# Three single-pass products with split operands in place of one float32 product, in a vision-transformer layer

## The chip, the cores and the metric

The kernel runs on one core of one Trainium2 chip. The metric is the device time of one execution in microseconds (us), median over runs. A change of less than 0.2% (about 4 us here) can't be told from none.

The core has five engines with instruction streams of their own: TensorE (PE, matrix products; its weight loads stand in the profile as PEld), VectorE (DVE), ScalarE (ACT), GpSimd (POOL) and SyncE (SP, which here only issues DMAs). Each works through its stream in order and meets the others through semaphores.

## The reference, cut to what matters

64 images of 224x224 are cut into 196 patches, embedded into 256 features, and get a class token, so 197 tokens. Then one attention layer and one feed-forward layer follow, each with a residual.

```python
h = patches @ W.T + b                                    # 64 x 196 x 256, then the class token ahead
# attention on the normalised h
q, k, v = silu(x @ Wq.T), silu(x @ Wk.T), silu(x @ Wv.T)
scores = (q/(|q|+eps)) . (k/(|k|+eps)) * |q| * sq * |k| * sk      # 16 heads of 16 features
out = softmax(where(causal, scores, -inf)) @ v
h = h + out @ Wo.T
# feed forward on the normalised h
y = square(relu(x @ W_fc.T)) @ W_proj.T                  # 256 -> 1024 -> 256
mem = 0
for _ in range(5):                                       # spikes counted over five steps
    mem = 0.9*mem + y - (mem > 1);  spikes += (mem_new > 1)
h = h + spikes / 5
```

The last step compares y with thresholds. Here all products other than those inside attention are therefore kept at float32 accuracy, and the scores are built from three bf16 parts of q and k.

## The kernel before

Two images make a pair (394 tokens); there are 32 pairs. Features stand on the 128 partitions and tokens along the free axis for most tiles. For one pair the steps are: `embed_mm` (12 float32 products of 392 columns), `turn1` (transposes to token rows), `stats1`, `rstd1`, `apply1` (layer norm), `back1` (transposes back), `back1_out` (copy to `lnT`), `qk_mm` (four chunks of 128 features, `c`, of two products each), `tanh_qk` and `silu_qk` (2*silu as (1+tanh)*x in `s2`), `square` (into `sq`), `norm_mm` (sums of squares per head as float32r products), `over_norm` and `gate` on POOL, `g_mm`, `q_hat`, the three bf16 parts of q and k, `restack` (DMAs into the layout for the scores), `v_mm` and the parts of v, `score`, `smax` (row maxima), `max_rows`, `st`, `exp`, `p1`, `p2`, `pv` (32 heads' worth, `n`), `o`, `o_div`, `ot`, `wo_mm`, `residual`, `turn2`, layer norm 2, `back2`, `back2_out` (to `l2T`), `ffn1_mm` (eight chunks `f` of two products), `relu`, `square_relu` (POOL), `ffn2_mm` (16 products), `spikes` (12 DVE steps into `cn`), `store`.

The pairs are software-pipelined. A table STEPS_AT (lines 98 to 179) gives every step of every kind a place on a scale where a pair has length SLOTS = 32. `order()` (line 182) folds the places into one round and gives each step a lag in pairs, and every engine issues its own steps of each round in that order (`run`). In a round PE thus works on the attention of one pair, on the feed-forward part of a pair that is two behind, and on the embedding and q, k, v of the pairs that are one or two ahead. Lines 193 to 230 deal the eight PSUM banks to the uses: three banks D for the dense products, two S for scores, two T for the transposed scores, one O. A step that fills a bank waits until the bank's former user has freed it.

A float32 matrix product is issued as two records of PE in the trace, a float32r or bf16 product as one. Each record has its weight load (LDWEIGHTS, PEld).

The lines to look for: L424 embedding, L456 transposes back, L466 q and k, L474 V, L483 norms, L491 g, L502/L504 scores, L523 to L527 transposed scores, L543 to L548 pv, L566 wo, L575 FFN1, L586 FFN2 (all PE); L625 the two copies out of the transposes back, L637 square, L695/L698 exponentials (ACT); L765 silu, L782 q_hat, L796/L800 maxima, L811 p2, L829 residual (DVE); L923 the third part of q and k, L938 square of relu (POOL).

## Time and profile before

| | us |
|---|---|
| median of 3 runs | 2212.36 (2211.37 to 2214.17) |
| the profiled execution | 2213.25 |
| its span, first to last instruction | 2211.3 |
| PE busy | 2110.7 (95%) |
| DVE busy | 1735.3 (78%) |
| ACT busy | 1456.2 (66%) |
| POOL busy | 1032.0 (47%) |
| mean granted TensorE clock | 0.975 of full speed |

Busy times are unions over an engine's instructions. A matmul's record lasts longer than its share of the array, since the records of consecutive matmuls overlap. What one costs PE in a stream is therefore read from start to start, not from its duration. The rest of this document calls that its spacing. A row of the timeline gives the start, the duration of the merged rows, the engine, the line, and the number of instructions merged (x4); the spacing in it is the distance to the start of the next PE row divided by that number.

### The profile page before, as it was taken

The page shows a single profiled execution, that of the slowest core. Times are in us where ns is not written, and L with a number is a line of the kernel's source. Part 1 is how long each engine was busy: PE and PEld are TensorE (multiplying, and loading weights), DVE is VectorE, ACT ScalarE, POOL GpSimd, SP SyncE. Part 2 cuts the span into 40 slices and gives each one's busy share as a digit, 9 for nine tenths or more (in the row PEclk, how much of TensorE's full clock was granted, in tenths as well). Part 3 has the DMA queues.
Part 4 walks back from the last instruction along what each step waited for, and adds up shares of the span by engine and source line. Part 5 has one row for each costly group of instructions (what it writes and reads, how often), then busy time and mean ns, then how long its engine had stood idle before and what let it go on. Part 6 is the DMA issues. An engine that isn't in the chain of part 4 may idle for free.

```text
span 2211.3 us, 52649 instructions
## 1 busy us (share of the span) xinstructions
PE 2110.7 (95%) x17280; PEld 1435.7 (65%) x17280; DVE 1735.3 (78%) x7228; ACT 1456.2 (66%) x4001; POOL 1032.0 (47%) x2372
## 2 busy tenths in 40 slices
PE   4789999999999999999999999999999999999886
PEld 2456666666666666666666666666666666666663
DVE  4577888887888888888888788888788888878863
ACT  2467766667766667776666777666777666677651
POOL 1335454445445445545444554544554544455421
PEclk8789999999999999999999999999999999999998
DMA  3212222112222112222211222220222221121100
GB/s 129 78 57 68 75 76 69 37 57 64 75 75 75 52 41 68 67 75 76 75 34 54 64 75 75 75 65 27 68 67 75 75 76 36 51 64 53 53 9 15
DMA packets 73598, 138.26 MB, mean 63 GB/s; under 512 B 14064, under 2 KB 64368, under 8 KB 68976
## 3 DMA queue, kind: packets, MB, share of 16 engines
q1 hardware_dynamic: 73328, 134.89, 20.4%
q8 instruction: 141, 2.31, 0.4%
q14 instruction: 129, 1.06, 0.2%
HBM read 43.26 MB, written 12.91 MB: 25 GB/s over the span
## 4 chain that ended last, share of the span: by engine, by line
PE 88%; DVE 5%; ACT 2%; issue 1%; DMA 1%; POOL 1%; SPq 0%; ACTq 0%; DVEq 0%
PE bankD L586 16%; PE bankD L575 13%; PE bankD L424 12%; PE bankD L466 8%; PE bankD L474 5%; PE bankD L566 4%; PE bankT L527 4%; PE bankT L525 4%; PE bankS L504 4%; PE bankD L491 2%; PE bankD L434 2%; PE bankD L456 2%; PE bankS L502 2%; PE bankT L523 2%; PE bankO L543 1%; DVE p L811 1%
## 5 line engine op out<-in xcount | busy, mean ns | idle before, releaser
L695 ACT ACTIVATE p<-bankT 128x266 f16<-128x266 f32 x1024 | 398.5, 389 | 466.1 <-PE bankT L527 252.0
L811 DVE TENSOR_TENSOR p<-bankT,p 128x266 f16<-128x266 f32 x1024 | 428.0, 426 | 205.4 <-ACT bankT L698 202.2
L800 DVE CUSTOM_DVE_ANT_0 bankS<-bankS,rowmask 128x197 f32<-128x197 f32 x1024 | 409.3, 400 | 0.0
L698 ACT ACTIVATE bankT<-bankT 128x266 f32<-128x266 f32 x1024 | 386.9, 385 | 0.0
L575 PE MATMUL bankD<-l2T,wfc 128*128 128x394 f32 x1024 | 383.8, 503 | 1.0 <-issue 0.6
L586 PE MATMUL bankD<-hs,wproj 128*128 128x394 f32 x1024 | 382.2, 503 | 0.0
L796 DVE CUSTOM_DVE_ANT_0 bankS<-bankS,rowmask 69x69 f32<-69x69 f32 x1024 | 238.7, 233 | 93.4 <-PE bankS L504 86.9
L938 POOL TENSOR_TENSOR hs<-rr 128x394 f32<-128x394 f32 x256 | 215.5, 842 | 205.3 <-ACT rr L711 205.3
L932 POOL TENSOR_TENSOR ot<-o,rd 128x128 f32<-128x128 f32 x256 | 109.9, 434 | 412.0 <-DVE rd L823 409.4
L424 PE MATMUL bankD<-x_sb,wtok 128*128 128x392 f32 x768 | 283.5, 500 | 8.7 <-DMA btok<-b_tok 8.7
L527 PE MATMUL bankT<-keymask,eyeb 128*128 128x197 bf16 x1024 | 258.5, 252 | 0.0
L525 PE MATMUL bankT<-qst,kst 99*128 99x197 bf16 x1024 | 256.1, 250 | 0.0
L504 PE MATMUL bankS<-kst,qst 96*128 96x197 bf16 x1024 | 241.1, 252 | 0.0
L586 PEld LDWEIGHTS bankD<-hs,wproj 128*128 128x128 f32 x1024 | 180.2, 190 | 88.3
L575 PEld LDWEIGHTS bankD<-l2T,wfc 128*128 128x128 f32 x1024 | 179.9, 193 | 87.5 <-issue 4.1
L523 PE MATMUL bankT<-qst,kst 99*128 99x69 bf16 x1024 | 201.5, 197 | 12.0 <-DVE p L811 6.1
L502 PE MATMUL bankS<-kst,qst 96*128 96x69 bf16 x1024 | 193.5, 198 | 10.9 <-DVE mx L800 8.7
L543 PE MATMUL bankO<-vst,p 128*128 128x51 bf16 x1024 | 189.7, 189 | 8.5 <-DVE p L811 7.7
L466 PE MATMUL bankD<-lnT,wqk 128*128 128x394 f32 x512 | 196.8, 518 | 0.8 <-issue 0.8
L424 PEld LDWEIGHTS bankD<-x_sb,wtok 128*128 128x128 f32 x768 | 138.3, 193 | 77.8 <-DMA btok<-b_tok 8.7
L547 PE MATMUL bankO<-vst,p 69*128 69x51 bf16 x1024 | 187.7, 187 | 0.0
L544 PE MATMUL bankO<-vst,p 128*128 128x51 bf16 x1024 | 186.1, 185 | 0.0
(109 smaller groups left out, 5515.2 us busy)
## 6 DMA issues: line engine op xcount, KB each, us to landing
qst<-part SPq DMA_DIRECT2D x192, 197.0 KB, 3.3
kst<-part SPq DMA_DIRECT2D x192, 197.0 KB, 3.0
x_sb<-x_t SPq DMA_DIRECT2D x32, 1176.0 KB, 5.5
out_t<-cn SPq DMA_DIRECT2D x32, 394.0 KB, 2.8
qst<-mp SPq DMA_DIRECT2D x192, 6.2 KB, 2.0
wfc<-w_fc SPq DMA_DIRECT2D x1, 1024.0 KB, 8.8
wproj<-w_proj SPq DMA_DIRECT2D x1, 1024.0 KB, 10.8
wtok<-w_tok SPq DMA_DIRECT2D x1, 768.0 KB, 4.5
```

The costliest lines, as they stand in the source:

```text
L424: mm = pe.matmul(psum_of("embed", m, p)[:, 0:2 * PATCHES], wtok[:, k, m * P:(m + 1) * P], x_sb[:, k, :], start=(k == 0), stop=(k == KC - 1))
L466: mm = pe.matmul(psum_of("qk", c, p)[:, 0:T2], wqk[:, k, c * P:(c + 1) * P], lnT[:, k, :], start=(k == 0), stop=(k == DC - 1))
L504: pe.matmul(s[:, TAIL:PCOLS], qst[b][0:KROWS, at, q0 + TAIL:q0 + TOK], kst[b][0:KROWS, k0:k0 + TOK], start=True, stop=True).then_inc(full_ ...
L523: pe.matmul(t[:, 0:TAIL], kst[b][:, k0 + P:k0 + 2 * P], qst[b][:, at, q0 + P:q0 + TOK], start=True, stop=False, skip_group_check=True)
L525: pe.matmul(t[:, TAIL:PCOLS], kst[b][:, k0:k0 + P], qst[b][:, at, q0:q0 + TOK], start=False, stop=False, skip_group_check=True)
L527: pe.matmul(t[:, 0:TOK], eyeb[:, :], keymask[:, :], start=False, stop=True, skip_group_check=True).then_inc(full_of("st", n, p), 1)
L575: mm = pe.matmul(psum_of("ffn1", f, p)[:, 0:T2], wfc[:, k, f * P:(f + 1) * P], l2T[:, k, :], start=(k == 0), stop=(k == DC - 1))
L586: mm = pe.matmul(psum_of("ffn2", m, p)[:, 0:T2], wproj[:, f, m * P:(m + 1) * P], hs[:, f, :], start=(f == 0), stop=(f == FC - 1))
L695: act.activation(p1[:, n % 2, 0:PCOLS], psum_of("st", n, p)[:, 0:PCOLS], ACT.Exp)
L698: act.activation(psum_of("st", n, p)[:, 0:PCOLS], psum_of("st", n, p)[:, 0:PCOLS], ACT.Exp).then_inc(s_p1, 1)
L800: dve.tensor_tensor_reduce(out=tail, in0=tail, in1=rowmask[:, TAIL:PCOLS], scale=1.0, scalar=2 * NEG, op0=ALU.add, op1=ALU.max, accum_out= ...
L811: dve.tensor_tensor(p2[:, n % 2, 0:PCOLS], psum_of("st", n, p)[:, 0:PCOLS], p1[:, n % 2, 0:PCOLS], ALU.subtract).then_inc(free_of("st", n, ...
```

## The change

- **Products.** Each float32 product of FFN1, of q and k and of V becomes three float32r products that accumulate in the same bank: upper half of the weights times upper half of the activations, upper weights times lower activations, lower weights times upper activations. The upper half is the value as float32r holds it, the lower half is the rest. In V the activations are the stationary operand, as before.
- **Splitting the activations.** `back1_out` and `back2_out` (ACT) now write the upper halves `lnH`, `l2H`. New steps `back1_rest` and `back2_rest` (DVE, two each per pair) subtract them from the PSUM bank into `lnL`, `l2L` and free the bank. `qk_mm` and `ffn1_mm` wait for those.
- **Splitting the weights.** Once, at the start: `split_proj` on DVE for q, k and V (their DMAs land in `tv` and `ot`), `split_w` on POOL for FFN1 (landing in `hs`).
- **Space.** `s2` and `v2` go: silu writes in place into `th` and `tv`. `sq` has two quarters instead of four. `cn` is the same memory as `rr`. The three small tiles `r2`, `nwr`, `rinv` of `over_norm` have memory of their own.
- **Waits that follow from it.** `norm_mm` has four steps of two products, one for each chunk, and the squares of chunks 2 and 3 wait for the norms of chunks 0 and 1. `relu` of a pair's first two chunks waits for the store of the pair before. The store is issued in an earlier round.
- **Order.** The whole table STEPS_AT is new; the diff below shows only some of its lines.

```diff
-    "back1_out": (-23.146, -22.073),
-    "qk_mm": (-21.877, -21.320, -20.366, -18.819),
+    "back1_out": (-22.245, -22.230),
+    "back1_rest": (-22.703, -22.407),
+    "split_proj": (-42.890, -39.647),
+    "qk_mm": (-22.376, -20.660, -20.002, -18.990),
...
-        "back1": ("D", [("back1_mm", m, "back1_out", m) for m in range(2)]),
+        "back1": ("D", [("back1_mm", m, "back1_rest", m) for m in range(2)]),
...
-        "back2": ("D", [("back2_mm", m, "back2_out", m) for m in range(2)]),
+        "back2": ("D", [("back2_mm", m, "back2_rest", m) for m in range(2)]),
...
-        s2 = sb("s2", [P, 4, T2])
-        sq = sb("sq", [P, 4, T2], F32R)
-        r2, nwr, rinv = (th[0:4 * HEADS, j, 0:QCOLS] for j in range(3))
+        sq = sb("sq", [P, 2, T2], F32R)
...
-        v2 = sb("v2", [P, 4, D])
+        r2, nwr, rinv = (sb(name, [4 * HEADS, QCOLS])[:, :] for name in ("r2", "nwr", "rinv"))
...
-        cn = sb("cn", [P, DC, T2])
...
+        cn = rr
...
+        wfcf = hs[:, :, P:P + 256]
+        wqkf = tv[:, :, :].rearrange("p (k a) d -> p k (a d)", k=DC)
+        wvf = ot[:, 0:2, :, :].rearrange("p k h d -> p k (h d)")
...
                 for k in range(DC):
-                    mm = pe.matmul(psum_of("qk", c, p)[:, 0:T2], wqk[:, k, c * P:(c + 1) * P], lnT[:, k, :],
-                                   start=(k == 0), stop=(k == DC - 1))
+                    upper, lower = wqkH[:, k, c * P:(c + 1) * P], wqkL[:, k, c * P:(c + 1) * P]
+                    pe.matmul(y, upper, lnH[:, k, :], start=(k == 0), stop=False)
+                    pe.matmul(y, upper, lnL[:, k, :], start=False, stop=False)
+                    mm = pe.matmul(y, lower, lnH[:, k, :], start=False, stop=(k == DC - 1))
...
                 for k in range(DC):
-                    mm = pe.matmul(psum_of("v", t, p)[0:r, 0:D], lnT[:, k, n0:n0 + r], wv[:, k, :],
-                                   start=(k == 0), stop=(k == DC - 1))
+                    y = psum_of("v", t, p)[0:r, 0:D]
+                    upper, lower = lnH[:, k, n0:n0 + r], lnL[:, k, n0:n0 + r]
+                    pe.matmul(y, upper, wvH[:, k, :], start=(k == 0), stop=False)
+                    pe.matmul(y, upper, wvL[:, k, :], start=False, stop=False)
+                    mm = pe.matmul(y, lower, wvH[:, k, :], start=False, stop=(k == DC - 1))
...
-            def norm(p, b, k):
-                pe.wait_ge(s_sq, 4 * (p + 1))
-                wait_free(pe, "norm", 0, p)
-                for j, x0 in ((0, 0), (1, T2 - QCOLS)):
-                    for c in range(4):
...
+            def norm(p, b, c):
+                pe.wait_ge(s_sq, 4 * p + c + 1)
+                if c == 0:
+                    wait_free(pe, "norm", 0, p)
+                for j, x0, r0 in ((0, 0, 2 * HEADS), (1, T2 - QCOLS, 0)):
+                    mm = pe.matmul(psum_of("norm", 0, p)[0:4 * HEADS, 0:QCOLS], hrows[:, c, r0:r0 + 4 * HEADS],
+                                   sq[:, c % 2, x0:x0 + QCOLS], start=(j == 0 and c == 0), stop=(j == 1 and c == 3))
+                if c < 3:
+                    mm.then_inc(s_nm, 1)
+                else:
+                    mm.then_inc(full_of("norm", 0, p), 1)
...
+                if p == 0:
+                    pe.wait_ge(s_wsplit, 2)
+                y = psum_of("ffn1", f, p)[:, 0:T2]
                 for k in range(DC):
-                    mm = pe.matmul(psum_of("ffn1", f, p)[:, 0:T2], wfc[:, k, f * P:(f + 1) * P], l2T[:, k, :],
-                                   start=(k == 0), stop=(k == DC - 1))
+                    upper, lower = wfcH[:, k, f * P:(f + 1) * P], wfcL[:, k, f * P:(f + 1) * P]
+                    pe.matmul(y, upper, l2H[:, k, :], start=(k == 0), stop=False)
+                    pe.matmul(y, upper, l2L[:, k, :], start=False, stop=False)
+                    mm = pe.matmul(y, lower, l2H[:, k, :], start=False, stop=(k == DC - 1))
...
+            def back1_out(p, b, m):
+                wait_full(act, "back1", m, p)
+                act.activation(lnH[:, m, :], psum_of("back1", m, p)[:, 0:T2], ACT.Copy).then_inc(s_ln, 1)
...
+                else:
+                    act.wait_ge(s_nm, 3 * p + c - 1)
+                act.activation(sq[:, c % 2, :], th[:, c, :], ACT.Square, scale=0.5).then_inc(s_sq, 1)
...
+                if p > 0 and f < 2:
+                    act.wait_ge(s_out, 16 * p)
...
+            def split_proj(p, b, part):
+                if p > 0:
+                    return
+                upper, lower, whole = ((wqkH, wqkL, wqkf), (wvH, wvL, wvf))[part]
+                dve.wait_ge(s_wp, 16 * len(projections))
+                dve.tensor_copy(upper[:, :, :], whole).then_inc(s_psplit, 1)
+                dve.wait_ge(s_psplit, 2 * part + 1)
+                dve.tensor_tensor(lower[:, :, :], whole, upper[:, :, :], ALU.subtract).then_inc(s_psplit, 1)
+
+            def back1_rest(p, b, m):
+                dve.wait_ge(s_ln, 2 * p + m + 1)
+                dve.tensor_tensor(lnL[:, m, :], psum_of("back1", m, p)[:, 0:T2], lnH[:, m, :],
+                                  ALU.subtract).then_inc(free_of("back1", m, p), 1)
...
+            def split_w(p, b, half):
+                if p > 0:
+                    return
```

How the streams change is shown at three places. First PE in a middle round, at the norms. Before, all four chunks of q and k are done, and the eight norm products (L483, `sq`) follow in one piece:

```order
L523 MATMUL bankT<-qst,kst 128x69
L525 MATMUL bankT<-qst,kst 128x197
L527 MATMUL bankT<-keymask,eyeb 128x197
L483 MATMUL bankD<-sq,hrows 64x198 x8
L502 MATMUL bankS<-kst,qst 128x69
L504 MATMUL bankS<-kst,qst 128x197
```

Now one chunk of q and k is six products (L484 to L486), and a quarter of the norms (L507) stands directly behind the third chunk, ahead of the fourth:

```order
L484 MATMUL bankD<-lnH,wqkH 128x394
L485 MATMUL bankD<-lnL,wqkH 128x394
L486 MATMUL bankD<-lnH,wqkL 128x394
L484 MATMUL bankD<-lnH,wqkH 128x394
L485 MATMUL bankD<-lnL,wqkH 128x394
L486 MATMUL bankD<-lnH,wqkL 128x394
L507 MATMUL bankD<-sq,hrows 64x198 x2
L550 MATMUL bankT<-qst,kst 128x69
L552 MATMUL bankT<-qst,kst 128x197
L554 MATMUL bankT<-keymask,eyeb 128x197
```

The norms moved from one place behind the chunks to four places, two of them between products of other kinds that the scores need.

Second, DVE in a middle round, ahead of the first silu of q and k. Before (L796 and L800 are the maxima of a head's scores, L811 is p2):

```order
L811 TENSOR_TENSOR p<-bankT,p 128x266 x3
L796 ISA bankS,mx<-bankS,rowmask 69x69
L796 ISA mx 69x1
L800 ISA bankS,mx<-bankS,rowmask 128x197
L800 ISA mx 128x1
L765 SCALAR_TENSOR_TENSOR s<-th,bankD 128x394
```

Now (L896 is `back1_rest`, L817 the silu):

```order
L896 TENSOR_TENSOR lnL<-bankD,lnH 128x394 x2
L848 ISA bankS,mx<-bankS,rowmask 69x69
L848 ISA mx 69x1
L852 ISA bankS,mx<-bankS,rowmask 128x197
L852 ISA mx 128x1
L863 TENSOR_TENSOR p<-bankT,p 128x266 x2
L817 SCALAR_TENSOR_TENSOR th<-th,bankD 128x394
```

The two subtractions of `back1_rest` stand between the maxima, and what is behind them on DVE waits with them.

Third, POOL at the start of the program, where the first pair's third parts of q and k (L923) are made. Now the split of the FFN1 weights (L1016, L1019) stands ahead of the last of the four:

```order
L981 TENSOR_TENSOR tv<-tv,vst 128x256
L994 TENSOR_TENSOR part<-th,part 128x394 x3
L1016 CAST wfcH<-hs 128x2048
L1019 TENSOR_TENSOR wfcL<-hs,wfcH 128x2048
L994 TENSOR_TENSOR part<-th,part 128x394
L981 TENSOR_TENSOR tv<-tv,vst 69x256
```

Before, the four L923 had no other large instruction of a later stage between them.

## Rows read from the trace of the kernel before

**Rows 1.** The page: busy time of each engine, and the chain's shares
```profile
PE 2110.7 (95%) x17280; PEld 1435.7 (65%) x17280; DVE 1735.3 (78%) x7228; ACT 1456.2 (66%) x4001; POOL 1032.0 (47%) x2372
...
PE 88%; DVE 5%; ACT 2%; issue 1%; DMA 1%; POOL 1%; SPq 0%; ACTq 0%; DVEq 0%
PE bankD L586 16%; PE bankD L575 13%; PE bankD L424 12%; PE bankD L466 8%; PE bankD L474 5%; PE bankD L566 4%; PE bankT L527 4%; PE bankT L525 4%; PE bankS L504 4%; PE bankD L491 2%; PE bankD L434 2%; PE bankD L456 2%; PE bankS L502 2%; PE bankT L523 2%; PE bankO L543 1%; DVE p L811 1%
```

**Rows 2.** Timeline, PE: the norm products of two pairs, ten pairs apart
```profile
601.39 0.96 PE L483 MATMUL bankD<-sq,hrows 128*64 128x198 f32 x8
...
1253.00 0.96 PE L483 MATMUL bankD<-sq,hrows 128*64 128x198 f32 x8
```

**Rows 3.** Busy time in the window of those ten pairs; then clock, DMA
```profile
601.39:1253.00 651.61, 644.52 (x5405) 441.39 (x5401) 535.68 (x2251) 452.63 (x1250) 322.76 (x740) 1.00 0.22 64
```

**Rows 4.** Waits in that window, DVE: us in total, times, longest
```profile
DVE p L811 <- ACT bankT L698: 60.0, 85, 2.1
DVE bankS L796 <- PE bankS L504: 26.4, 50, 0.8
```

**Rows 5.** Timeline, PE: one chunk of FFN1, one of V, with their successors
```profile
1040.49 1.51 PE L575 MATMUL bankD<-l2T,wfc 128*128 128x394 f32 x4
1041.85 0.20 PE L502 MATMUL bankS<-kst,qst 96*128 96x69 bf16 x1
...
1012.24 1.02 PE L474 MATMUL bankD<-wv,lnT 128*69 128x256 f32 x4
1013.10 0.20 PE L502 MATMUL bankS<-kst,qst 96*128 96x69 bf16 x1
```

**Rows 6.** Timeline, PE, then weight loads (PEld): bf16 products, then the norms, float32r
```profile
1057.24 0.25 PE L525 MATMUL bankT<-qst,kst 99*128 99x197 bf16 x1
1057.33 0.25 PE L527 MATMUL bankT<-keymask,eyeb 128*128 128x197 bf16 x1
1057.35 0.96 PE L483 MATMUL bankD<-sq,hrows 128*64 128x198 f32 x8
1058.16 0.21 PE L502 MATMUL bankS<-kst,qst 96*128 96x69 bf16 x1
...
1057.33 0.78 PEld L483 LDWEIGHTS bankD<-sq,hrows 128*64 128x64 f32 x8
```

**Rows 7.** Timeline, PE and weight loads: g, float32r with 128 weight columns
```profile
1008.67 0.46 PE L491 MATMUL bankD<-g_sb,hcols 64*128 64x198 f32 x2
1009.07 0.20 PE L543 MATMUL bankO<-vst,p 128*128 128x51 bf16 x1
...
1008.67 0.29 PEld L491 LDWEIGHTS bankD<-g_sb,hcols 64*128 64x128 f32 x2
```

**Rows 8.** Groups by line and shape, whole trace: count | busy us, mean ns
```profile
L483 PEld LDWEIGHTS bankD<-sq,hrows 128*64 128x64 f32 x256 | 24.8, 135 | 3.5 <-ACT sq L637 3.5
L491 PEld LDWEIGHTS bankD<-g_sb,hcols 64*128 64x128 f32 x256 | 40.0, 197 | 40.2 <-issue 25.4 <-POOL g_sb L905 8.4
L829 DVE TENSOR_TENSOR h<-bankD,hA 128x394 f32<-128x394 f32 x64 | 33.2, 557 | 0.9 <-PE bankD L566 0.9
```

**Rows 9.** Timeline, ACT and PE: the copies of the transposes back, then q and k
```profile
1045.77 0.89 ACT L625 ACTIVATE lnT<-bankD 128x394 f32<-128x394 f32 x2 [0.52 <-PE bankD L456]
...
1046.76 0.90 PE L466 MATMUL bankD<-lnT,wqk 128*128 128x394 f32 x2
```

**Rows 10.** Timeline of the start, DVE, POOL and PE
```profile
18.75 0.68 DVE L744 CAST hcols<-hs 64x1024 fp32r<-64x1024 f32 x1
...
21.68 0.75 DVE L757 BATCH_NORM_STATS2 st<-nt 128x6 f32<-128x256 f32 x2 [1.76 <-ACT nt L614]
...
63.10 0.93 POOL L923 TENSOR_TENSOR part<-th,part 128x394 bf16<-128x394 f32 x1 [3.80 <-ACT part L677]
64.32 0.93 POOL L923 TENSOR_TENSOR part<-th,part 128x394 bf16<-128x394 f32 x1 [0.29 <-ACT part L677]
...
69.89 0.20 PE L502 MATMUL bankS<-kst,qst 96*128 96x69 bf16 x1 [0.95 <-DMA kst<-part]
```

More of the change, by code:

```diff
@@ L177 @@
-    "spikes": (82.480, 83.915, 84.417, 84.466, 84.858, 85.942, 88.581, 89.423, 89.907, 90.183, 90.389, 91.045),
-    "store": (115.928,),
+    "load_x": (-46.283,),
+    "embed_mm": (-35.593, -34.665, -34.057, -32.968, -31.136, -30.944),
+    "embed_out": (-32.203, -30.283),
+    "turn1_mm": (-29.017, -28.804),
+    "turn1_out": (-28.011, -27.851),
+    "stats1": (-27.936, -27.824),
+    "rstd1": (-27.517,),
+    "apply1": (-24.491, -24.162, -23.433, -23.362),
+    "back1_mm": (-23.601, -23.274),
@@ new lines @@
+    "o_div": (31.665, 36.404, 38.974, 39.637, 42.132, 48.001, 50.237, 57.984),
+    "ot_mm": (52.129, 56.100),
+    "ot_out": (51.563, 55.939),
+    "wo_mm": (57.756, 58.311),
+    "residual": (59.543, 59.583),
+    "turn2_mm": (59.911, 61.007),
+    "turn2_out": (60.095, 61.181),
+    "stats2": (60.984, 61.168),
+    "rstd2": (61.836,),
+    "apply2": (64.910, 64.974, 65.006, 65.429),
+    "back2_mm": (66.591, 66.652),
+    "back2_out": (67.300, 67.610),
+    "back2_rest": (66.286, 66.338),
+    "ffn1_mm": (68.157, 68.749, 69.426, 70.577, 70.701, 71.729, 75.476, 78.315),
@@ L179 @@
+    "relu": (68.772, 70.237, 72.151, 72.952, 73.116, 75.072, 76.539, 79.760),
+    "square_relu": (68.729, 69.010, 69.514, 71.779, 73.797, 74.202, 75.434, 80.638),
+    "ffn2_mm": (79.484, 80.890, 82.063, 82.101, 84.680, 84.727, 85.656, 87.274),
+    "spikes": (83.244, 83.456, 83.686, 84.700, 85.738, 85.972, 88.885, 89.025, 89.903, 90.127, 90.671, 90.918),
+    "store": (82.273,),
 }
@@ L570, in ffn1 @@
             def ffn1(p, b, f):
+                if p == 0 and f == 0:
+                    pe.wait_ge(s_w, 16 * len(weights))
                 wait_freed(pe, "back2", 0, p)
@@ L856, in _ @@
                 "stats2": lambda p, b, k: stats(p, k, "turn2", st2, mv2, s_bn2, s_ag2),
-                "spikes": spikes})
+                "split_proj": split_proj, "back1_rest": back1_rest, "back2_rest": back2_rest, "spikes": spikes})
         @block.gpsimd
```

191 lines of the change are left out of this document (99 added, 92 removed), and 30 rows, old and new, of the table STEPS_AT.

## The prediction, made before the changed kernel had run

> **What bounds the kernel now.** I read the page first. PE is busy 2110.7 of 2211.3 us, DVE 1735.3, and the chain that ended last lies on PE for 88% of the span, over twenty lines and most of all on the float32 products [rows 1]. So PE's stream is the bound, and no single wait. The timeline then gives the period: the norms of two pairs that are ten apart start at 601.39 and 1253.00, so one pair takes 65.16 us [rows 2]. In that window PE is busy 644.52 of 651.61 us, DVE 535.68 (53.6 a pair, 82%), ACT 45.3 a pair, POOL 32.3, and the clock is granted in full (1.00, the 2.4 GHz level) [rows 3]. The waits of the window show why DVE is idle for 11.6 us a pair: 6.0 of them are waits of p2 for the second exponential, 2.6 waits of the maxima for a score [rows 4]. PE is full, DVE has 11.6 us a pair to spare, and what takes work from PE shows in the end almost one to one, until DVE's spare time is used up.
>
> **The products.** What a product costs is its spacing. A chunk of FFN1 (two float32 products, four records) takes from 1040.49 to 1041.85, 1.36 us [rows 5]; I take 1.355. A chunk of V takes 1012.24 to 1013.10, 0.86 us [rows 5]. The new operation, a float32r product of 394 columns with 128 weight columns, isn't in the trace. The nearest is the norm product: float32r, 198 columns, 64 weight columns. Its eight weight loads span 0.78 us; less the 0.135 of the last that is seven spacings, 0.092 us each [rows 6, 8]. A column thus takes at most 0.467 ns, so 394 columns take 0.183 us if all of it goes by columns. A bf16 product of 197 columns takes 1057.24 to 1057.33, under 0.09 [rows 6], 0.083 if it is one column for each cycle of 2.4 GHz. If 0.083 of the 0.092 goes by columns and 0.009 is fixed, 394 columns take 0.165 + 0.009 = 0.174. I take 0.174, nearer to two such rows, and keep 0.166 (nothing fixed) and 0.183 as ends.
>
> The loads: 128 weight columns of float32r take (0.29 - 0.19) = 0.10 us from one load to the next, with 0.19 the duration of one [rows 7, 8]. In the norms the first load starts 0.02 ahead of its product and eight loads fit in the time of eight products [rows 6], so a load runs under the product before it. 0.10 is hidden under 0.174. For V the product has 256 columns, 0.107 to 0.120 us, about the length of a load: 0.115.
>
> - q and k, and FFN1: 12 chunks a pair, each 6 x 0.174 = 1.04 for 1.355: -0.31, in all -3.7 (ends -4.3 and -3.1).
> - V: 4 chunks, each 6 x 0.115 = 0.69 for 0.86: -0.7 (ends -0.9 and -0.5).
> - Norms: the same eight products, but in four places. Each place pays an entry and an exit; the whole step now takes 0.81 for eight spacings of 0.092 (0.74), so 0.07 for one entry and exit [rows 6]. Three more, some ahead of a 128-column load: +0.3 (ends +0.1 and +0.5).
>
> PE's stream gets 4.1 us a pair shorter (4.9 to 2.9).
>
> The Trainium skill has a spacing of its own for such products: TensorE: Matmul & The Clock Gate, section Back-to-back issue gap, gives N/2.4 plus 2.5 ns, an estimate of 0.167 us for 394 columns and 0.109 for 256. By it the chunks would save 4.2 and 0.8 us in place of 3.7 and 0.7; the norm row is 0.007 above that formula, which is why it isn't used.
>
> **What is added.** `back1_rest` and `back2_rest` are four DVE instructions a pair that read a bank and a tile of 394 columns, as the residual does: 0.557 us [rows 8], 2.0 to 2.2 a pair. DVE goes to 55.7 a pair, which at a period near 62 is 90%. Its time is hidden by the 11.6 of spare time, which shrinks to 6. If that cover were gone, each of them would be paid in full.
>
> Two of the four stand in a chain that PE waits for. Before, the two copies out of the transposes back ran from 1045.77 to 1046.66, and q and k started at 1046.76, 0.10 behind [rows 9]. PE had just enough other work. Now a subtraction of 0.5 us follows the second copy, PE has the same scores and pv between (the same five head steps), so q and k start 0.5 us later: +0.5. Queued behind q and k on PE are the next transposed scores, for which ACT waits, and then p2 on DVE. `back2_rest` is in the same form, but there PE has two transposes and the maxima's turn in between as well, so 0. If DVE is late with them both cost more.
>
> The new waits on the squares: the third square waits for the first norms, which stand a whole chunk and more earlier on PE; the fourth follows it. I count 0, up to 0.3. In-place silu, `rr` for `cn`, the store in an earlier round: SP then holds back restacks until the spikes are done, and these have most of a round; 0, up to 0.5. The fuller DVE makes small waits of p2 and of the maxima longer: +0.3 (0 to 2). No row shows that; I take a little because the same waits were 8.6 us a pair with 18% spare time and now have to fit in 10%.
>
> Period: 65.16 - 4.1 + 0.5 + 0.3 = 61.9 us, a gain of 3.3.
>
> **Start and end.** I count the gain for 28 pairs (the first three or four intervals wait on chains, not on PE's stream): -92. At the start DVE splits the projection weights: casts and subtractions of 1024 and 512 columns, with 0.68 for a cast of 1024 [rows 10] and 1.0 to 1.4 for the subtraction (0.557 for 394 columns, less its fixed part), 2.9 in all, of which the idle 1.76 ahead of L757 [rows 10] hides most: +1. POOL splits 2048 columns: at 0.93 for 394 columns of the third part [rows 10] the subtraction is 4.6, the cast half to all of that, 7.4 in all. It stands between the third and the fourth L923, which started at 63.10 and 64.32; the first score at 69.89 waited for the DMA behind the fourth [rows 10]. So all of pair 0's scores come 6 to 7 us later: +6.5. The first pair's shorter products give back 2. At the end FFN1 of the last two pairs gives 5. Together about +0.5.
>
> The profiled execution took 2213.25, 1.95 more than its span of 2211.3. 2211.3 - 92 + 0.5 = 2119.8 of span, 2121.8 with what lies around it. The median of the runs before is 0.9 below the profiled execution, so about 2121.
>
> **Rivals.**
> 1. The new order leaves fewer waits than the old. For it: a new table for every step, and 0.7 us a pair in which PE is idle outright [rows 3], with more inside its overlapping records. Against: DVE is fuller. The added waits vanish and 0.7 of the old go: period 60.4, 28 x 4.8 = 133, so 2080.
> 2. DVE binds in part. For it: 90% busy, in order, with 85 waits of p2 in ten pairs, the longest 2.1 us [rows 4]. Half of PE's gain is lost: period 63.4, 2165.
> 3. DVE becomes the bound, slower than before. Its idle time of 11.6 a pair is latency of the chain score, exponentials, p2 and stays as it is: 53.6 + 2.1 + 11.6 = 67.3, 2.1 more a pair, 2272. It decides as soon as more than 65.16 - 55.7 = 9.5 of the 11.6 stay. Against: a good part of the idle time is DVE waiting because PE is in a long product, and that part shrinks with PE.
> 4. Weight loads don't hide, slower than before. Each product then costs 0.10 + 0.166: a chunk 1.60 (+0.24, twelve times), V 1.26 (+0.40, four times): +4.5 and the waits of 0.8, so 5.3 x 28 = 148, 2361. It decides from 0.05 exposed a product. The norms speak against it [rows 6]. The same page of the Trainium skill, TensorE: Matmul & The Clock Gate, says under What overlaps and what doesn't that a weight load overlaps a running matmul only when its row group differs; the loads here use all rows, so by that rule this rival holds. The trace disagrees where eight loads with all rows loaded lie within eight products.
> 5. The change doesn't make a product cheap: float32r with 128 weight columns streams at half the rate. For it: two g products take 1008.67 to 1009.07, 0.20 each for 198 columns [rows 7]. Against: g has 64 rows and its neighbours have more, so the time around it may be a switch. At 0.39 a product a chunk is 2.36: +12 a pair and +3 for V, near 2630.
>
> **Chances.** Forecast 0.57 (own range 2090 to 2150), first rival 0.15, second 0.18, third 0.05, fourth 0.03, fifth 0.02. Only the third to fifth are slower than before by more than 0.2%, the smallest step that this kernel's measurement can tell: slower 0.10, between them 0.01, faster 0.89. The range leaves out the slower cases and the far ends of the first two: 2072 to 2178.
>
> **What would show it.** Products: the spacing inside a chunk of FFN1 should be 0.17 to 0.18, and a chunk about 1.05; 0.27 means exposed loads, 0.39 half the rate. V: chunk 0.7. DVE: busy near 55.7 a pair with 6 idle; if instead its idle time stays near 10, the third rival holds. The period from one pair's norms to those ten pairs on: 619. PE ahead of the first q and k chunk: a wait of half a microsecond ended by DVE. The first score near 76. The prediction is wrong if the period is under 60.5 or over 63.3, or if the chunk isn't 1.0 to 1.1.

## The result: 2187 us, and the profile after

| us | before | after |
|---|---|---|
| median | 2212.34 (4 runs) | 2187.07 (4 runs, 2186.27 to 2189.86) |
| profiled execution, its span | 2213.25, 2211.3 | 2189.86, 2188.0 |

The ratio is 0.9887, 95% interval 0.9870 to 0.9904: 25 us faster. The forecast was 91 us faster, with 2072 to 2178 as the range; the result lies outside. The sign was right, the size was not. Both of the signs that the prediction named for its being wrong have come: the period is over 63.3 us (64.4), and a chunk of FFN1 takes more than 1.1 us from its first product to the next instruction (1.18 in the rows below).

The page of the changed kernel, busy times and chain, answers to [rows 1]:

```profile
PE 2040.8 (93%) x18304; PEld 1552.7 (71%) x18304; DVE 1802.4 (82%) x7360; ACT 1468.9 (67%) x4001; POOL 1032.1 (47%) x2374
...
PE 68%; DVE 17%; ACT 8%; issue 3%; POOL 2%; DMA 1%; SPq 0%; ACTq 0%; DVEq 0%; POOLq 0%
```

The chain that ended last lay on PE for 88% before and lies on it for 68% now; DVE has gone from 5% to 17% and ACT from 2% to 8%. That row alone says that PE now often starts something because another engine has let it.

The timeline, PE, shows the first of the four norm steps of two pairs that are ten apart, answers to [rows 2]. Below it stands the windows view between them (time, busy PE, PEld, DVE, ACT, POOL, clock, DMA share, GB/s), answers to [rows 3]:

```profile
595.13 0.35 PE L507 MATMUL bankD<-sq,hrows 128*64 128x198 f32 x2
...
1239.24 0.35 PE L507 MATMUL bankD<-sq,hrows 128*64 128x198 f32 x2
```
```profile
595.13:1239.24 644.11, 623.28 (x5721) 475.12 (x5720) 555.56 (x2291) 457.15 (x1251) 320.87 (x740) 1.00 0.22 65
```

One pair takes 64.41 us for 65.16; forecast 61.9. PE is idle outright for 20.8 us in ten pairs, 7.1 before. DVE is busy 55.6 a pair, which is the 55.7 of the forecast, but idle for 8.9 and not 6. The clock is granted in full in both windows (1.00).

The waits of PE in these ten pairs (us in total, times, longest), and the two largest of DVE, of the changed kernel; in the second block those of PE in the kernel before:

```profile
PE bankD L484 <- DVE lnL L896: 5.8, 10, 0.6
PE bankD L595 <- DVE rr L915: 4.5, 10, 0.5
PE bankD L450 <- DVE l2L L901: 3.8, 10, 0.4
PE bankD L595 <- DVE th L834: 2.8, 10, 0.3
PE bankT L550 <- DMA qst<-mp: 2.3, 3, 0.9
...
DVE bankS L848 <- PE bankS L531: 37.4, 60, 1.9
DVE p L863 <- ACT bankT L748: 20.7, 52, 0.6
```
```profile
PE bankD L566 <- DVE th L782: 5.1, 10, 0.6
PE bankS L502 <- DVE mx L800: 1.3, 8, 0.2
PE bankT L523 <- DMA qst<-mp: 0.2, 1, 0.2
```

PE's named waits are 19.2 us for 6.6. Four of the five are for DVE, at the same four places in each pair: ahead of the first q and k chunk for the rest `lnL`, ahead of each of the two Wo chunks for a bank (the last spike step of a half holds one, `q_hat` the other), and ahead of the transposes to token rows (`turn1`, L450) of a pair three further on, for the bank that `back2_rest` holds. The fifth is for a DMA of the row maxima. DVE's own waits of p2 fell from 60.0 to 20.7, those of the maxima rose from 26.4 to 37.4 [rows 4].

**The balance of a pair.** The waits view names only idle time between records that don't overlap. I also took all distances between the starts of PE's records over 18 pairs and counted as wait what exceeds the usual distance of such neighbours; the rest is PE's stream. The period is measured. How it divides depends on what is taken as usual: another choice puts 0.5 to 0.7 us more of each kernel into the stream, but gives much the same change between the two kernels (-2.9 and +2.0).

| us a pair | period | stream (change) | waits (change) |
|---|---|---|---|
| before | 65.24 | 63.12 | 2.12 |
| after, forecast | 61.9 | (-4.1) | (+0.8) |
| after, measured | 64.36 | 60.01 (-3.1) | 4.35 (+2.2) |

The stream's saving came out 1.0 short and the waits 1.4 over. Times 28 pairs that is 67 us, and the forecast missed by 66.

### The profile page after: what moved, and what is told of

It is laid out like the page before. It is cut to its first block, busy times and chain, and to the rows that moved or that the text cites. A ratio compares the mean times of both kernels' runs of the same rounds, so it can differ in the third digit from the quotient of the medians.

```text
span 2188.0 us, 54999 instructions
## 1 busy us (share of the span) xinstructions
PE 2040.8 (93%) x18304; PEld 1552.7 (71%) x18304; DVE 1802.4 (82%) x7360; ACT 1468.9 (67%) x4001; POOL 1032.1 (47%) x2374
## 3 DMA queue, kind: packets, MB, share of 16 engines
q1 hardware_dynamic: 74224, 134.82, 20.8%
## 4 chain that ended last, share of the span: by engine, by line
PE 68%; DVE 17%; ACT 8%; issue 3%; POOL 2%; DMA 1%; SPq 0%; ACTq 0%; DVEq 0%; POOLq 0%
PE bankD L622 14%; PE bankD L440 8%; PE bankD L610 4%; PE bankD L611 3%; PE bankD L612 3%; PE bankT L554 3%; PE bankT L552 3%; DVE rr L915 3%; PE bankS L531 3%; DVE p L863 3%; PE bankD L484 3%; ACT nt L656 3%; PE bankD L595 2%; PE bankD L485 2%; PE bankD L486 2%
## 5 line engine op out<-in xcount | busy, mean ns | idle before, releaser
L852 DVE CUSTOM_DVE_ANT_0 bankS<-bankS,rowmask 128x197 f32<-128x197 f32 x1024 | 409.1, 400 | 0.0
L748 ACT ACTIVATE bankT<-bankT 128x266 f32<-128x266 f32 x1024 | 382.1, 385 | 0.0
L622 PE MATMUL bankD<-hs,wproj 128*128 128x394 f32 x1024 | 376.3, 500 | 0.0
L440 PE MATMUL bankD<-x_sb,wtok 128*128 128x392 f32 x768 | 289.1, 508 | 8.5 <-DMA btok<-b_tok 8.5
L994 POOL TENSOR_TENSOR part<-th,part 128x394 bf16<-128x394 f32 x128 | 119.7, 935 | 323.2 <-ACT part L727 323.2
L531 PE MATMUL bankS<-kst,qst 96*128 96x197 bf16 x1024 | 246.5, 254 | 0.0
L529 PE MATMUL bankS<-kst,qst 96*128 96x69 bf16 x1024 | 198.9, 201 | 9.4 <-DMA kst<-part 4.5
L570 PE MATMUL bankO<-vst,p 128*128 128x51 bf16 x1024 | 191.7, 190 | 12.6 <-DVE p L863 12.4
L610 PE MATMUL bankD<-l2H,wfcH 128*128 128x394 f32 x512 | 196.0, 383 | 1.6 <-DVE l2L L901 1.2
L574 PE MATMUL bankO<-vst,p 69*128 69x51 bf16 x1024 | 188.6, 187 | 0.0
L572 PE MATMUL bankO<-vst,p 128*128 128x51 bf16 x1024 | 187.1, 185 | 0.0
L571 PE MATMUL bankO<-vst,p 128*128 128x51 bf16 x1024 | 187.0, 185 | 0.0
L575 PE MATMUL bankO<-vst,p 69*128 69x51 bf16 x1024 | 187.0, 185 | 0.0
```

The costliest lines, as they stand in the source:

```text
L440: mm = pe.matmul(psum_of("embed", m, p)[:, 0:2 * PATCHES], wtok[:, k, m * P:(m + 1) * P], x_sb[:, k, :], start=(k == 0), stop=(k == KC - 1))
L531: pe.matmul(s[:, TAIL:PCOLS], qst[b][0:KROWS, at, q0 + TAIL:q0 + TOK], kst[b][0:KROWS, k0:k0 + TOK], start=True, stop=True).then_inc(full_ ...
L610: pe.matmul(y, upper, l2H[:, k, :], start=(k == 0), stop=False)
L622: mm = pe.matmul(psum_of("ffn2", m, p)[:, 0:T2], wproj[:, f, m * P:(m + 1) * P], hs[:, f, :], start=(f == 0), stop=(f == FC - 1))
L748: act.activation(psum_of("st", n, p)[:, 0:PCOLS], psum_of("st", n, p)[:, 0:PCOLS], ACT.Exp).then_inc(s_p1, 1)
L852: dve.tensor_tensor_reduce(out=tail, in0=tail, in1=rowmask[:, TAIL:PCOLS], scale=1.0, scalar=2 * NEG, op0=ALU.add, op1=ALU.max, accum_out= ...
```

## The experiments

The median of the kernel before is 2211 to 2213 us in every set. A ratio is always against it, with its 95% interval. "A pair" means the period in steady state. Of each edit only the lines that matter are shown; "..." marks what is left out.

**1, 2. The subtractions of the rests.** In the first run all four are left out (the lower halves of the activations are zeros), and the banks go free with the upper halves. In the second the chain is the same, but four subtractions on a scratch tile (`dmy`, the last line below) keep DVE's load.

```diff
-        "back1": ("D", [("back1_mm", m, "back1_rest", m) for m in range(2)]),
+        "back1": ("D", [("back1_mm", m, "back1_out", m) for m in range(2)]),
...
+                dve.tensor_tensor(dmy[:, :], dmy[:, :], dmy[:, :], ALU.subtract).then_inc(s_dm, 1)
```

> The changed kernel without back1_rest and back2_rest: the lower halves of the activations stay zero, the copies of ScalarE free the banks, so DVE has four instructions a pair less (2.1 us) and no chain passes through them. Its period was 64.3 us a pair against 65.2 before. Theory A (the subtractions sit in the chain bank - copy - subtraction - product, and TensorE waits there 0.7 us at q and k and 0.5 us at the next transposes): period about 63.1, time 2187 - 28 x 1.2 = 2153. Theory B (DVE is too full; its load counts, not its place): the whole 2.1 us come back, 2187 - 28 x 2.1 = 2128. Theory C (the new order is worse than the old one, whatever DVE does): 2175 to 2190.

> As e1_no_rest, but DVE runs a subtraction of 394 columns on a tile of its own wherever back1_rest and back2_rest stood, and waits for nobody there: the load of DVE is kept, the waits of the chain are gone. Theory A: as e1, within 10 us (2150 to 2163). Theory B: as the changed kernel, 2180 to 2190. Theory C: 2175 to 2190 too, but then e1 reads the same.

Measured: 2170.34 (0.9808, 0.9793 to 0.9822) and 2178.26 (0.9843, 0.9829 to 0.9858). Without them 17 us are gained, and about half of it, 9 us, by the chain alone (a subtraction takes 0.57 us in both places). PE's waits, of the second run:

```profile
PE bankT L551 <- DVE p L871: 6.8, 10, 0.7
PE bankD L596 <- DVE rr L922: 4.5, 10, 0.5
PE bankO L571 <- DVE p L871: 3.0, 10, 0.3
PE bankD L596 <- DVE th L842: 2.9, 10, 0.3
```

The waits for `lnL` and `l2L`, 9.6 us in ten pairs, are gone, and 9.8 us of waits for p2 stand in a new place. So a wait that one sees is only in part a gain when it goes: PE runs on to the next thing that DVE has not done.

**3. The old order on the changed kernel.** The table `STEPS_AT` of before, with the new steps put in behind what they follow, the norm steps in two places and the store at 91.2. One of its rows:

```diff
-    "ffn1_mm": (68.157, 68.749, 69.426, 70.577, 70.701, 71.729, 75.476, 78.315),
+    "ffn1_mm": (67.766, 68.199, 69.984, 70.842, 71.850, 72.516, 76.243, 78.408),
```

> The changed kernel with the table of the kernel before; the new steps are put directly behind those that they follow (the subtractions behind the second copy, the norms in two pairs behind the third and the fourth chunk of q and k), and the store just behind the spikes. Theory C: the new order is what cost, and the old one lets the shorter stream through: 2130 to 2150. Theories A and B: the old order has no more room for the subtractions than the new one, so the same or slower, 2180 to 2215.

Measured: 2201.94 (0.9951, 0.9936 to 0.9966). The waits rise to 5.2 a pair; the largest of PE is new:

```profile
PE bankO L569 <- DVE p L862: 15.7, 20, 1.4
```

**4. The new order on the kernel before.** Only its table is replaced; the row above changes the other way, and the norms stay one step.

> The kernel before with only its table of order taken from the changed kernel; FFN1, q, k and V stay whole float32 products, and no halves are split. The table of before on the changed kernel had cost 15 us (2201.94 against 2187). Theory A (the new table is better by itself, because it asks for the products in another order round the score loop): about 2198, 14 us under before. Theory B (the table fits the shorter products and nothing else): 2212 to 2235, no gain or a loss. If A, the waits per pair of before fall under 2.1 us; if B they rise at the places where the table now asks for a product earlier than ScalarE or VectorE can feed it.

Measured: 2239.03 (1.0128, 1.0113 to 1.0143). The new order costs the kernel before 28 us and saves the changed one 15. It belongs to the change. In my count both kernels' streams are 0.37 us a pair longer with it (63.50 for 63.12, 60.01 for 59.64); by the other choice of what is usual it is 0.3 for the changed kernel and about 1 for the one before, so that it is longer is shown, and its size is not. I haven't separated where. What the products save is thus read at a fixed order: about 3.5 a pair, in time 52 us with the new order and 10 with the old. How much of the same saving comes through hangs on the order.

**5. Two of the three products.** The changed kernel without the product of the lower half of the weights (FFN1, q, k, V), which shortens PE's stream further and leaves the other engines' work as it is.

```diff
                     pe.matmul(y, upper, l2H[:, k, :], start=(k == 0), stop=False)
-                    pe.matmul(y, upper, l2L[:, k, :], start=False, stop=False)
-                    mm = pe.matmul(y, lower, l2H[:, k, :], start=False, stop=(k == DC - 1))
+                    mm = pe.matmul(y, upper, l2L[:, k, :], start=False, stop=(k == DC - 1))
```

> The changed kernel with two of the three products: the one with the lower half of the weights is left out in FFN1, q, k and V. TensorE's stream is 12 x 2 x 0.18 + 4 x 2 x 0.117 = 5.3 us a pair shorter, DVE and ScalarE do what they did. If TensorE's stream were still all that binds (as the prediction had it): 2187 - 28 x 5.3 = 2039. Theory A and B (waits that don't shrink with the stream): only a part comes through, 2110 to 2160, and DVE's idle time a pair falls from 8.9 to 6 or less.

Measured: 2107.24 (0.9525, 0.9509 to 0.9541). The stream is another 5.3 a pair shorter and the period 2.4, so the waits are 7.2: 45% comes through. PE's waits, the first four:

```profile
PE bankT L548 <- DVE p L860: 7.0, 10, 0.7
PE bankD L593 <- DVE rr L912: 6.9, 10, 0.7
PE bankD L484 <- DVE lnL L893: 5.8, 10, 0.6
PE bankD L450 <- DVE l2L L898: 3.8, 10, 0.4
```

**6, 7. Less work for DVE.** The six middle spike steps of each pair are left out, about 3 us of DVE, in the changed kernel and in the one before.

```diff
+                elif j < STEPS - 1:
+                    return
                 elif j < STEPS:
-                    dve.wait_ge(s_cn, 8 * p + 4 * m + j)
+                    dve.wait_ge(s_cn, 2 * p + m + 1)
```

> The changed kernel with 6 of its 12 spike steps a pair left out (thresholds 2 to 4), so DVE has 3.0 us a pair less, in the stretch from FFN2 to wo, where DVE is busy 89% and TensorE waits 1.1 us a pair for wo. Theory D (TensorE, DVE and ScalarE are coupled so tightly that each passes on about half of what its stream loses): period 64.3 - 1.2 to 1.8, time 2137 to 2153. Theory E (only TensorE's stream and a few fixed waits count, DVE has room): 2175 to 2187, as the removed subtractions gave only 17 us for 2.1.

> The same cut in the kernel before (6 of 12 spike steps left out, DVE 53.6 to 50.6 us a pair). Its stream on TensorE is 3.1 us longer and its waits only 2.1 us. Theory D in its strong form (coupling everywhere): as much as in e5, 2165 to 2180. If instead TensorE was the plain bound before and DVE's share of the bound is new: at most the 0.65 us at wo comes back, 2194 to 2212.

Measured: 2171.48 (0.9819, 0.9803 to 0.9836), 16 us under the changed kernel, and 2207.18 (0.9984, 0.9975 to 0.9994), 4 us under the kernel before. The same work is felt about four times as much after the change.

**8, 9. Two attempts at a better kernel.** One FFN1 chunk is moved so that it covers the wait for `lnL`; then, on top, GpSimd takes over the last spike step and the rest of the k chunks from DVE (1.9 us of DVE a pair).

```diff
-    "ffn1_mm": (68.157, 68.749, 69.426, 70.577, 70.701, 71.729, 75.476, 78.315),
+    "ffn1_mm": (68.157, 68.749, 69.426, 70.577, 70.701, 72.735, 75.476, 78.315),
```

> The changed kernel with one chunk of FFN1 (the sixth, 1.1 us) moved on TensorE from ahead of the transposes back to behind them, so that it covers the wait for the subtractions (0.7 us a pair ahead of the first chunk of q and k). If that wait is a loss by itself: 2187 - 28 x 0.6 = 2170. If the wait only moves (the maxima and exponentials behind it are late anyway, as theory D says): 2178 to 2190.

> t1 with two more moves that keep the result: the last of the six spike steps of either half goes to GpSimd as a scaling and an addition (1.0 us a pair off DVE), and the rests of the two k chunks go there too (1.2 us off DVE, 1.7 us on GpSimd, which is busy 32 of 64 us). Theory D: half of 2.2 comes through, with what t1 gives 2145 to 2160. Theory E: as t1. A third possibility: GpSimd, in order, delays the third parts of q and k, the scores wait for their DMA, and it is slower than t1.

Measured: 2200.39 (0.9954, 0.9939 to 0.9968) and 2201.33 (0.9957). The wait for `lnL` is gone from the list, and 3.8 us in ten pairs now end at `DVE mx L852`: 13 us slower than the changed kernel. The table also deals the banks, so the moved chunk gives three uses another bank, and the 13 us are not the price of its place alone. The second has 1.9 us less of DVE and is no faster; whether the moved steps come later on GpSimd, I haven't separated.

**10. A third buffer for p1 and p2.** I suspected the loop from score over exponential and p2 to the product with V.

```diff
-        p1 = sb("p1", [P, 2, PWIDE], F16)
-        p2 = sb("p2", [P, 2, PWIDE], F16)
+        p1 = sb("p1", [P, 3, PWIDE], F16)
+        p2 = sb("p2", [P, 3, PWIDE], F16)
...
-                if SLOTS * p + n > 1:
-                    act.wait_ge(s_pv, SLOTS * p + n - 1)
+                if SLOTS * p + n > 2:
+                    act.wait_ge(s_pv, SLOTS * p + n - 2)
```

> The changed kernel with three buffers for the two halves of the exponentials (p1, p2) in place of two, so that ScalarE may begin the exponential of slot n when the product with V of slot n-3 is done, not n-2. Theory F (the loop score product, exponential, half, rest, product with V is what takes back the saved stream, through its two buffers): waits fall from 4.35 by 1 to 1.5 us per pair and the time is about 2150 to 2160. Theory G (the loop is bound by its two PSUM banks or by the in-order queue of ScalarE, or the waits have their places elsewhere): 2180 to 2190, the same as the changed kernel within 7 us.

Measured: 2187.19 (0.9895, 0.9879 to 0.9912), the same as the changed kernel, with the same waits. The buffers are not it.

**11, 12. One exponential less in each slot.** In both kernels the second exponential is left out, and p2 takes the larger of score and p1.

```diff
             def exp_full(p, b, n):
-                act.activation(psum_of("st", n, p)[:, 0:PCOLS], psum_of("st", n, p)[:, 0:PCOLS],
-                               ACT.Exp).then_inc(s_p1, 1)
+                return
...
-                                  ALU.subtract).then_inc(free_of("st", n, p), 1)
+                                  ALU.max).then_inc(free_of("st", n, p), 1)
```

> The changed kernel with the second exponential of each of the 12 slots left out (VectorE takes the larger of the score and the first half in its place, so p2 is not the rest of the exponential any more); it takes about 12 us per pair off ScalarE and some 0.95 us off each way from a score product to its product with V. Theory F (that way, ScalarE being busy 83 percent of the stretch from FFN1 to FFN2, takes back half of the saved stream): waits fall from 4.35 to 2 to 2.5 us per pair, period 62.2, about 2120. Theory D (VectorE's queue alone is what takes it back): waits fall by at most 0.5, about 2175 to 2185.

> The kernel before with the same second exponential left out (VectorE takes the larger of the score and the first half). Its waits are 2.1 us per pair. Theory F (the same loop bounds, but with the longer stream hardly ever): falls by 0.5 to 1 us per pair, 2180 to 2197. Theory D: 2205 to 2212. Against e9_one_exp it tells what the change is worth where ScalarE is out of the way: F says the full 3.1 us per pair, so about 75 to 85 us between the two; D says no more than the 25 us of the kernels as they stand.

Measured: 2150.32 (0.9726, 0.9711 to 0.9740) and 2205.73 (0.9977, 0.9967 to 0.9986): 37 us off the changed kernel, 5 or 6 off the one before. ACT's busy time fell by 9 us a pair, not 12. Between the two kernels lie 55 us, where the kernels as they stand have 25. The edit takes both ACT's time and a step out of the chain from score to p2; which of the two counts, it doesn't tell.

**13, 14. All three loads out.** No rests, no second exponential, half of the spike steps; and the kernel before with the two of these that it has.

> The changed kernel with three things left out at once: the four subtractions of the rests of the activations (lower halves are zeros), the second exponential of each slot, and 6 of the 12 spike steps. Each by itself had given 17, 37 and 16 us. Theory F (coupled engines: each load is felt by itself and they add): 2187 - 70 = 2117 us, waits on TensorE back at some 2.2 us per pair, near what the kernel before has. Theory S (they are three ways to relieve the same place): 2140 to 2150, no better than the exponentials alone.

> The kernel before with the second exponentials and 6 of the 12 spike steps left out (it has no rests to leave out). Alone they gave 5.5 and 4 us. Both theories: 2200 to 2206. Read with e10_three_loads_out it gives what the change is worth where ScalarE and VectorE are out of the way: by theory F about 85 us, near the 91 of the forecast; by theory S about 55, as with the exponentials alone.

Measured: 2098.5 (0.9485, 0.9471 to 0.9499) and 2203.05 (0.9959, 0.9944 to 0.9973). The three edits give 89 us together and 17 + 37 + 16 = 70 apart; they don't relieve the same place, as the second theory had it, they help each other. The windows view over ten pairs and PE's waits, with the loads out of the changed kernel:

```profile
572.47:1189.11 616.64, 613.29 (x5722) 474.67 (x5721) 507.33 (x2192) 366.75 (x931) 319.78 (x740) 1.00 0.23 68
```
```profile
PE bankT L550 <- DMA qst<-mp: 2.4, 3, 1.1
PE bankD L518 <- ACT oT L752: 0.2, 1, 0.2
```

and out of the kernel before:

```profile
600.80:1250.30 649.50, 643.52 (x5405) 441.44 (x5401) 510.10 (x2191) 369.81 (x930) 322.75 (x740) 1.00 0.22 64
```
```profile
PE bankD L566 <- DVE th L781: 5.0, 10, 0.5
```

In the first, no named wait for DVE is left on PE, and PE is busy for 613.3 of 616.6 us. Between these two runs lie 104.5 us, and 3.3 us a pair (61.66 for 64.95). This is the change without its own cost, since its four subtractions are among the loads left out. That the period comes near the forecast's 61.9 is therefore no support for the forecast, which had the loads in.

**15. FFN1 alone.** The changed kernel with q, k and V as whole float32 products, two subtractions of rests fewer, in the new order.

```diff
-                    pe.matmul(y, upper, lnH[:, k, :], start=(k == 0), stop=False)
-                    pe.matmul(y, upper, lnL[:, k, :], start=False, stop=False)
-                    mm = pe.matmul(y, lower, lnH[:, k, :], start=False, stop=(k == DC - 1))
+                    mm = pe.matmul(y, wqkH[:, k, c * P:(c + 1) * P], lnH[:, k, :], start=(k == 0), stop=(k == DC - 1))
```

Here `wqkH` and `lnH` are whole float32 tiles.

> The changed kernel with FFN1 alone as three fp32r products; q, k and V are whole float32 products as before, in the new order, without the rests of the first normalisation. The stream is then 8 x 0.247 = 2.0 us per pair under that of the kernel before with the new order (2239.0 us), the full change 3.5. Theory F (each microsecond of stream is worth about half, wherever it is): 2239 - 2.0/3.5 x 52 = 2209. Theory Q (the q, k and V part gives little, its gain is eaten by the wait for the rest ahead of the first q/k chunk, 0.73 us per pair): 2190 to 2197. Theory R (the gain is in q, k and V, FFN1 loses its own at the score loop beside it): 2220 or more.

Measured: 2217.77 (1.0026, 1.0016 to 1.0037), 21 us under the kernel before with that order. Taken first, FFN1 gives 21 of the 52 us, and q, k and V on top of it 31, though FFN1 has the larger share of the stream (1.9 of 3.5 us a pair). Counted over 32 pairs, about a third of FFN1's saving comes through and three fifths of that of q, k and V. None of the three theories has it exactly. By the number the third is nearest, by which the gain is in q, k and V and FFN1 loses its own at the score loop; an even half of each is 9 us off.

**16. ScalarE's load lowered in the complete kernel.** GpSimd makes the second bf16 part of q and k.

```diff
-                act.activation(parts[1][:, c, :], th[:, c, :], ACT.Copy).then_inc(s_q2, 1)
...
+                pool.tensor_copy(parts[1][:, c, :], th[:, c, :]).then_inc(s_q2, 1)
```

> The changed kernel, complete, with the second bf16 part of q and k (4 copies per pair, 525 ns each on ScalarE, 2.1 us) made by GpSimd ahead of its third part. Theory F (ScalarE's load is felt at 37 us for some 12 us per pair): 6 to 8 us faster than the changed kernel, about 2180. Against it: GpSimd needs longer for a copy and its parts feed the scores by DMA; if that chain is late, 2190 to 2210.

Measured: 2191.90 (0.9905, 0.9889 to 0.9922), 5 us slower than the changed kernel though ACT has 1.5 us a pair less. No complete kernel that I tried beats the changed one. All the faster ones above leave something out of the computation.

## Why the prediction was right or wrong

- **What bounds the kernel.** PE's stream did bound the kernel before: 0.7 us a pair of named waits, and 9 us in all when two loads of ACT and DVE are taken out. The step that failed is the sentence behind it, that what takes work from PE shows "almost one to one, until DVE's spare time is used up". Between the two kernels as they stand the stream is 3.1 a pair shorter and the period 0.9, so under a third came through. Of what the products alone save, 52 us of 3.5 x 32 = 112 came through at the new order and 10 at the old, and 45% of the next 5.3 us a pair. DVE was never full: 8.9 us of it are idle in each pair while PE waits 4.4. With ACT's and DVE's loads lowered 3.3 us a pair came through, as much as the stream's saving. So these loads, or the steps that they stand in, are what held the saving back; that much the experiments show. How they do it I read from the waits and have not tested: what binds is not DVE's total but where it and ACT stand when PE arrives. Both work in order, and PE comes to each handover earlier than before, while the other side is no earlier. Each load shifts them a little at every handover. This fits that three different loads all count, and that removing one wait in part uncovers the next.
- **A product's spacing.** Forecast 0.174, with 0.166 to 0.183; measured 0.18. The rival of exposed loads is settled by the rows below: the load for the second product starts at 1043.79 and the one for the third at 1043.98, each while the product before it runs. Mis-sized by 0.006 five times and by more in the first product of a chunk.

The timeline, PE, of one chunk of FFN1 with its neighbours, then two of its weight loads, then one V chunk, changed kernel, answers to [rows 5]:

```profile
1043.68 0.25 PE L554 MATMUL bankT<-keymask,eyeb 128*128 128x197 bf16 x1
1043.71 0.43 PE L610 MATMUL bankD<-l2H,wfcH 128*128 128x394 f32 x1
1043.97 0.34 PE L611 MATMUL bankD<-l2L,wfcH 128*128 128x394 f32 x1
1044.16 0.34 PE L612 MATMUL bankD<-l2H,wfcL 128*128 128x394 f32 x1
1044.34 0.35 PE L610 MATMUL bankD<-l2H,wfcH 128*128 128x394 f32 x1
1044.52 0.34 PE L611 MATMUL bankD<-l2L,wfcH 128*128 128x394 f32 x1
1044.70 0.34 PE L612 MATMUL bankD<-l2H,wfcL 128*128 128x394 f32 x1
1044.89 0.21 PE L529 MATMUL bankS<-kst,qst 96*128 96x69 bf16 x1
...
1043.79 0.19 PEld L611 LDWEIGHTS bankD<-l2L,wfcH 128*128 128x128 f32 x1
1043.98 0.19 PEld L612 LDWEIGHTS bankD<-l2H,wfcL 128*128 128x128 f32 x1
...
1011.51 0.36 PE L497 MATMUL bankD<-wvH,lnH 128*128 128x256 f32 x1
1011.72 0.28 PE L498 MATMUL bankD<-wvL,lnH 128*128 128x256 f32 x1
...
1012.31 0.21 PE L550 MATMUL bankT<-qst,kst 99*128 99x69 bf16 x1
```

- **A chunk.** From the start of the bf16 product ahead of it to the start of the product behind it, the FFN1 chunk takes 1.21 here. The median of 54 such chunks is 1.19, and of 72 before 1.44. It saves 0.25, not 0.31: 12 times 0.25 is 3.0 a pair for 3.7. The float32r product's record begins 0.03 behind its neighbour's start instead of 0.09, so a chunk read from its own start looks 0.06 longer than it is.
- **V.** Spacing 0.118, forecast 0.115, but 0.80 us for the chunk in place of 0.69, as its first spacing is 0.21. Read from neighbour to neighbour like the FFN1 chunk, the four chunks take 0.15 less each than before (medians 0.79 for 0.95, 0.82 for 0.97, 1.04 for 1.19): -0.6 a pair for -0.7. The Trainium skill, TensorE: Matmul & The Clock Gate, Back-to-back issue gap, has a formula for the gap of a single isolated product, which gives an estimate of 0.167 and 0.109 for the two sizes; both lie under what the rows show. By what the same page says under What overlaps and what doesn't, each load, using all rows, would have been exposed; the rows show them under the products.
- **The norms.** Forecast +0.3. With products and norms alone the stream is 3.5 shorter at a fixed order, which is what chunks and V give together (3.0 + 0.6), so the norms cost no more than about 0.1. Of the 1.0 that the stream's saving is short, the chunks are thus 0.7, V 0.1 and the order 0.37, a term that the sum didn't have; the norms give 0.2 back. The ends of the sum add up to 5.1 and 3.1, not to 4.9 and 2.9.
- **What is added to DVE.** 2.0 to 2.2 a pair forecast, and 55.6 busy came out. The instruction is 0.56 as read from the residual. The prediction had its time hidden. Most of it is: of 4 x 0.57 x 32 = 73 us the load costs 8, by experiments 1 and 2, and the chain another 9.
- **The wait ahead of q and k.** +0.5 forecast, 0.6 measured (from start to start 0.7, for 0.1 before), ended by DVE as said. The timeline, changed kernel, of ACT, then DVE, then PE, answers to [rows 9]:

```profile
1038.94 0.89 ACT L661 ACTIVATE lnH<-bankD 128x394 fp32r<-128x394 f32 x2 [0.34 <-PE bankD L472]
...
1039.48 1.04 DVE L896 TENSOR_TENSOR lnL<-bankD,lnH 128x394 fp32r<-128x394 f32 x2 [0.36 <-ACT lnH L661]
...
1040.62 0.42 PE L484 MATMUL bankD<-lnH,wqkH 128*128 128x394 f32 x1 [0.57 <-DVE lnL L896]
```

- **`back2_rest` at 0** failed: not at FFN1, which has its cover, but at the next user of the bank, `turn1` of a later pair, 0.38 a pair named and 0.5 in my count. I had asked who reads `l2L`, not who waits for the bank that it reads from.
- **The fuller DVE at +0.3 (0 to 2)** is the step that was mis-sized most. With the wait at `l2L` taken apart, about 1.1 came, spread over Wo, g, scores and pv. The prediction said that no row showed the term, and took it small. DVE's two largest waits shrank by 28 us in ten pairs, and PE's grew by 13.
- **The squares at 0** hold: in the ten pairs no row of PE's waits has them.
- **Start and end.** POOL's split took 1.89 + 4.16 = 6.05 for 7.4, and the first score came at 72.67, not near 76 (69.89 before [rows 10]). The last norm product stands at nearly the same place in both orders, so start and end are read from it. In the fourth pair it comes 3.6 us later than before (215.2 for 211.6), where the prediction had 5.5, and from the same product of the last pair to the end it is 2.4 less (172.1 for 174.5), where it had 5. In all +1.2 for +0.5. That the splits cause the 3.6 is not shown: the kernel before in the new order, which has no splits, is 4.7 later at the same product (216.3).

The start, timeline of the changed kernel, POOL, then PE:

```profile
62.94 1.89 POOL L1016 CAST wfcH<-hs 128x2048 fp32r<-128x2048 f32 x1
64.92 4.16 POOL L1019 TENSOR_TENSOR wfcL<-hs,wfcH 128x2048 fp32r<-128x2048 f32 x1
...
72.67 0.24 PE L529 MATMUL bankS<-kst,qst 96*128 96x69 bf16 x1 [4.47 <-DMA kst<-part]
```

- **The rivals.** The second, half of PE's gain lost (2165), is nearest in mechanism, and it should have had the larger chance. Its number is 22 us off: nearly three quarters of the forecast's gain was lost, as the stream's saving was itself smaller. DVE's idle time, 8.9 of 11.6, lies midway between the third's premise, that it stays, and the forecast's 6. Exposed loads and half rate are out.

What stays open: why the new order lengthens the stream, and how the 2.2 us of new waits divide between ACT's and DVE's part. The loads were changed, but not the latency of each step by itself.

## What to carry to other kernels

When PE is 95% busy and a second engine 82%, don't book PE's saving in full: ask at each handover how long the other side has been ready, and count the saving only up to that lead. Here a little under half of what the products saved came through at the new order, a tenth at the old, and under a third between the two kernels. A single wait is no price: in experiment 2 its removal left new waits at the next handover, and in experiment 8 the kernel got slower. A step that holds a bank longer is to be followed to the next user of that bank, not only to the reader of its result. And an order tuned for one set of durations is part of the change: each of the two tables here is worse on the other kernel.

## What the hardware did that I had not expected

- float32r with 128 weight columns: 0.18 us for 394 columns, 0.118 for 256, loads hidden; the first product behind a bf16 one takes 0.21 to 0.26. Three of them in place of one float32 product (two records) save 18% of the chunk (0.25 of 1.355 us).
- GpSimd's subtraction of 2048 float32 columns took 4.16 us, 2.0 ns a column, where 394 columns of mixed types take 0.93 [rows 10], 2.4 ns a column. The cast took 1.89, 0.9 ns a column.
